# Attention scores from two-part float32r stacks, two heads at a time, with inputs also passed in turned

## The edit

The input list gets `x_cols`, `ctx_cols` and `mask_cols`, which the host lays out with features (keys for the mask) on partitions, and the transposes of the inputs are left out; `x` is still read for the residual. Queries and keys are split into two float32r parts. A stack has 48 rows (three products of parts), 50 with the rows that subtract the maximum. Two stacks, for two key heads, stand in rows 0 to 63 and 64 to 127, and each is multiplied by a matmul of its own, into one of two banks of a pair. Keys are on partitions in both passes. The maximum over keys is taken with a reduction that transposes 32x32 blocks, a transpose on TensorE and a second, small reduction, for each of four groups. A step has 16 beats, each with one pair for the maximum and one for the exponential; there is one pair of banks for each. The attention of a batch begins in beat 8 of the step that takes its maxima. All work is placed by beats in new tables, and `resid` has two buffers. On DRAM scratch the parts are float32, one tensor for each of four groups of queries.

```diff
-PAIRS = [(0, 0), (1, 0), (2, 0), (0, 1), (1, 1), (0, 2)]
-PARTS = 3
-STACK = HD * len(PAIRS)
-MROWS = STACK + PARTS
+HALF = 64
+STACK = 3 * HD
+MROWS = STACK + 2
...
-SLOTS = 32
+PAIRS = 16
+BEATS = 16
+ATTEND_AT = 8
+PV_AT = 10
+PE_WORK = [("mturn3", 16), ("y1.1", 33), ("y1.2", 33), ("y1.3", 34), ("k.0", -13), ("k.1", -13), ("mturn0", 4),
...
+DVE_WORK = [("top3", 16), ("add0", 32), ("turn1", 17), ("scale1", 18), ("back1", 19), ("stats0", 35), ("top0", 4),
+            ("add1", 36), ("turn2", 21), ("scale2", 22), ("back2", 23), ("stats1", 39), ("top1", 8), ("turn3", 25),
+            ("scale3", 26), ("back3", 27), ("top2", 12), ("turn0", 13), ("scale0", 14), ("back0", 15)]
...
-        s1_bank = [stack.enter_context(nc.psum_tensor(f"s1_bank{i}", [P, 512], F32)) for i in range(2)]
-        s2_bank = [stack.enter_context(nc.psum_tensor(f"s2_bank{i}", [P, 512], F32)) for i in range(2)]
+        s1_pair = stack.enter_context(nc.psum_tensor("s1_pair", [P, 2, 512], F32))
+        s2_pair = stack.enter_context(nc.psum_tensor("s2_pair", [P, 2, 512], F32))
...
+            def stack_group(b, par, g):
...
+                for h in range(2):
+                    top = HALF * h
+                    q_src = q_scratch[g].rearrange("a (d h n) l -> a d h (n l)", h=2, n=GROUPS)[:, :, h, :]
+                    q_dst = q_stack[par][:, GROUPS * g:GROUPS * (g + 1), :].rearrange("r n l -> r (n l)").bitcast(F32)
+                    sp.dma_start(q_dst[top:top + 2 * HD], q_src.rearrange("a d m -> (a d) m")).then_inc(stacked[g], 16)
+                    sp.dma_start(q_dst[top + 2 * HD:top + 3 * HD], q_src[0]).then_inc(stacked[g], 16)
...
-            def turn(t, i):
...
+            def score_pair(dst, par, i, height):
+                grp, st, pair = pair_at(i)
+                for h in range(2):
+                    r = slice(HALF * h, HALF * h + height)
+                    last = nc.tensor.matmul(dst[:, h, :], k_stack[par][r, grp, st * P:(st + 1) * P],
+                                            q_stack[par][r, GROUPS * grp + 2 * pair:GROUPS * grp + 2 * pair + 2, :],
+                                            start=True, stop=True)
+                return last
+
+            def scores_for_max(b, par, i):
+                if i % 4 == 0:
+                    pe.wait_ge(stacked[i // 4], STACKED * (b + 1))
+                due(pe, s1_used, PAIRS * b + i)
+                score_pair(s1_pair, par, i, STACK).then_inc(s1_ready, 1)
+
+            def scores(b, par, i):
+                if i % 4 == 0:
+                    pe.wait_ge(max_in[i // 4], 64 * (b + 1))
+                due(pe, exp_done, PAIRS * b + i)
+                score_pair(s2_pair, par, i, MROWS).then_inc(s2_ready, 1)
...
+            def exp_pair(b, i, general):
+                act.wait_ge(s2_masked if general else s2_ready, PAIRS * b + i + 1)
...
+                nc.scalar.activation(probs[:, 2 * (i % 4):2 * (i % 4) + 2, :], s2_pair[:, :, :], ACT.Exp).then_inc(exp_done, 1)
...
-                nc.vector.tensor_reduce(neg_max[:, :, head], tile, AX.X, ALU.max,
-                                        negate=True).then_inc(s1_used, 1)
+                nc.vector.tensor_reduce(tops[:, grp, st, :].rearrange("p (k n) -> p k n", k=2)[:, :, 16 * pair:16 * (pair + 1)],
+                                        s1_pair[:, :, :].rearrange("p k (n r) -> p k n r", r=32), AX.X, ALU.max,
+                                        apply_transpose=True).then_inc(s1_used, 1)
...
+            def top_rows(b, g):
+                n = GRPS * b + g + 1
+                dve.wait_ge(mturn_pe, n)
+                nc.vector.tensor_reduce(neg_max[:, g, :], turn_bank[0:64, 0:2 * P].rearrange("c (t r) -> c r t", r=32),
+                                        AX.X, ALU.max, negate=True).then_inc(top_taken, 1)
...
+                nc.vector.tensor_copy(max_rows[:, g, 0, :], neg_max[:, g, :]).then_inc(top_high, 1)
+                dve.wait_ge(top_high, n)
+                nc.vector.tensor_tensor(max_rows[:, g, 1, :], neg_max[:, g, :], max_rows[:, g, 0, :].bitcast(F32),
+                                        ALU.subtract).then_inc(max_rows_ready, 1)
```

More of the change, by code:

```diff
@@ L87 @@
[L87 to L102, removed]
+BEATS = 16
+ATTEND_AT = 8
+PV_AT = 10
+PE_WORK = [("mturn3", 16), ("y1.1", 33), ("y1.2", 33), ("y1.3", 34), ("k.0", -13), ("k.1", -13), ("mturn0", 4),
[3 rows of a table added]
+ACT_WORK = [("attn0", 16), ("c0", -16), ("c1", -15), ("x0", -14), ("x1", -13), ("attn1", 20), ("k", -10), ("v", -9),
+            ("attn2", 24), ("norm0", 41), ("vturn", -6), ("norm1", 42), ("q0", -5), ("q1", -4), ("attn3", 28),
+            ("q2", -3), ("q3", -2)]
@@ L116, in build, with exists, placed, attended @@
     assert (LT, ST, CH, L, S) == (2, 2, 4, 256, 256) and NB % 2 == 0 and NB >= 6
+    STEPS_BEFORE = range(-2, 2)
+    LOOP_START, LOOP_END = 2, NB - 3
+    STEPS_AFTER = range(NB - 2, NB + 1)
+    def exists(b):
+        return not isinstance(b, int) or 0 <= b < NB
+    def placed(work, t, par, s):
+        for name, k in work:
+            if k % BEATS == s:
+                b = t + 1 - k // BEATS
+                if exists(b):
+                    yield name, b, (par + 1 - k // BEATS) % 2
+    def attended(t, par, s):
+        i = (s - ATTEND_AT) % BEATS
+        k = ATTEND_AT + i
+        b = t + 1 - k // BEATS
+        return (i, b, (par + 1 - k // BEATS) % 2) if exists(b) else None
+    def weighted(t, par, s):
+        if (s - PV_AT) % 2:
+            return None
+        q = (s - PV_AT) % BEATS // 2
+        k = PV_AT + 2 * q
+        b = t + 1 - k // BEATS
+        return (q, b, (par + 1 - k // BEATS) % 2) if exists(b) else None
+    def pair_at(i):
+        return i // 4, i // 2 % 2, i % 2
     with ExitStack() as stack:
@@ L156, in build @@
         attn_parts = [[sb(f"attn_{n}{u}", [P, GRPS, L], F32R) for n in "hl"] for u in range(2)]
-        resid = sb("resid", [P, LT, H])
+        resid = [sb(f"resid{u}", [P, LT, H]) for u in range(2)]
         normed = sb("normed", [P, LT, H])
@@ L186, in build @@
         k_out = sem("k_out")
-        q_out = [sem(f"q_out{g}") for g in range(3)]
-        stacked = [sem(f"stacked{g}") for g in range(3)]
-        max_in = sem("max_in")
+        q_out = [sem(f"q_out{m}") for m in range(CH)]
+        stacked = [sem(f"stacked{g}") for g in range(GRPS)]
+        max_in = [sem(f"max_in{g}") for g in range(GRPS)]
         y_out = sem("y_out")
@@ L221, in build @@
         block = stack.enter_context(nc.Block())
[L223 to L231, removed]
         stage_wq = probs[:, 0:CH, :]
         stage_wo = probs[:, CH:2 * CH, :]
[L236 to L240, removed]
+        stage_wk = resid[0][:, 0, :].rearrange("p (c n) -> p c n", c=CH)
+        stage_wv = resid[0][:, 1, :].rearrange("p (c n) -> p c n", c=CH)
+        SCANS = 8
+        assert NB * L * S == SCANS * P * 2 * H
+        scan_buffer = [probs[:, 4:6, :], probs[:, 6:8, :], normed[:, :, :], resid[1][:, :, :]]
         @block.sync
@@ L255, in stack_group @@
[L255 to L266, removed]
@@ L328, in _ @@
-            sp.dma_start(c_in[:, :, :], rows(ctx_in[0])).then_inc(c_loaded, 16)
+                sp.wait_ge(q_out[g], 16 * (b + 1))
+                sp.sem_inc(sp_passed)
+                due(sp, s2_ready, PAIRS * (b - 2) + 4 * (g + 1))
+                if isinstance(b, int) and b < 2:
+                    sp.sem_inc(sp_passed)
+                    sp.wait_ge(consts, 8)
+                for h in range(2):
[4 more added lines that the diff above has]
+                    sp.dma_start(q_dst[top + 2 * HD:top + 3 * HD], q_src[0]).then_inc(stacked[g], 16)
+                    k_src = k_scratch.rearrange("a (d k) s -> a d k s", k=KVH)[:, :, 2 * g + h, :]
+                    sp.dma_start(k_stack[par][top:top + 2 * HD, g, :].bitcast(F32),
+                                 k_src[0].unsqueeze(0).broadcast_to([2, HD, S])).then_inc(stacked[g], 16)
+                    sp.dma_start(k_stack[par][top + 2 * HD:top + 3 * HD, g, :].bitcast(F32), k_src[1]).then_inc(stacked[g], 16)
@@ new lines, in task @@
+            def task(name, b, par, general):
+                if name == "c":
+                    if isinstance(b, int) and b == 0:
+                        return
+                    due(sp, turned_low, 4 * (b - 1) + 2)
+                    sp.dma_start(full[0][:, :, :], c_cols[b]).then_inc(c_loaded, 16)
+                if name == "x":
+                    if isinstance(b, int) and b == 0:
+                        return
+                    due(sp, turned_low, 4 * b)
+                    sp.dma_start(full[1][:, :, :], x_cols[b]).then_inc(x_loaded, 16)
+                if name == "k_out":
+                    sp.wait_ge(parts_done, 5 * b + 1)
+                    for g in range(GRPS):
+                        sp.sem_inc(sp_passed)
+                        due(sp, stacked[g], STACKED * b)
+                    sp.dma_start(k_scratch.rearrange("a p s -> p a s"), k_parts[:, :, :].bitcast(F32)).then_inc(k_out, 16)
```

(233 more changed lines are left out.)

589 lines of the change are left out of this document (171 added, 418 removed), and 3 rows, old and new, of the table PE_WORK.

## The program it belongs to

```python
q = x @ Wq + bq; k = ctx @ Wk + bk; v = ctx @ Wv + bv
scores = einsum('bkgld,bksd->bkgls', q, k) / sqrt(16) + mask
attn = softmax(scores)
y = einsum('bkgls,bksd->bkgld', attn, v).reshape(b, l, 512) @ Wo + bo + x
return (y - mean(y)) * rsqrt(var(y) + 1e-6) * gamma + beta
```

## The kernel as it stood

| what | value |
|---|---|
| median of 3 runs | 753.13 us (753.01 to 755.2) |
| profiled execution, its own time | 752.07 us |
| span of the profiled execution | 750.0 us |
| TensorE matmuls busy | 667.7 us (89%) |
| VectorE busy | 541.3 us (72%) |
| ScalarE busy | 500.4 us (67%) |
| GpSimd busy | 376.3 us (50%) |
| chain that ended last, TensorE's share | 67% |
| DMA, mean rate | 119 GB/s |

### Its profile

One profiled execution on the slowest core, in us unless ns is written; L12 is line 12 of the kernel. 1 busy time (PEld: TensorE's weight loads), 2 busy tenths in 40 slices (PEclk: granted clock), 3 DMA queues, 4 the chain that ended last, 5 costly groups with the idle time before them and its releaser, 6 DMA issues.

```text
span 750.0 us, 14627 instructions
## 1 busy us (share of the span) xinstructions
PE 667.7 (89%) x4418; PEld 399.9 (53%) x4418; DVE 541.3 (72%) x910; ACT 500.4 (67%) x1031; POOL 376.3 (50%) x412
## 2 busy tenths in 40 slices
PE   5485999989898999989898999989899998989694
PEld 5354646555555656555555656555565656534132
DVE  2574676878878687877868687887868687888444
ACT  5332777676777677676867677676867777656572
POOL 5450426372836546372845546373745547260524
PEclk9776999999999999999999999999999999989798
DMA  9844243453443534453443535353333543431102
GB/s 317 262 148 116 83 121 125 111 163 87 120 127 70 166 100 151 110 161 87 113 126 70 163 97 161 108 156 88 111 108 95 159 101 106 106 110 27 59 1 84
DMA packets 69742, 89.51 MB, mean 119 GB/s; under 512 B 7120, under 2 KB 44496, under 8 KB 69456
## 3 DMA queue, kind: packets, MB, share of 16 engines
q1 hardware_dynamic: 69712, 89.16, 40.9%
HBM read 64.23 MB, written 24.12 MB: 118 GB/s over the span
## 4 chain that ended last, share of the span: by engine, by line
PE 67%; issue 7%; DVE 7%; ACT 7%; DMA 6%; SPq 3%; POOL 2%; ACTq 0%; DVEq 0%; POOLq 0%
PE s_bank L542 13%; PE s_bank L528 13%; PE sum_bank L554 12%; PE bank_b L503 10%; PE bank_c L511 6%; PE bank_a L511 6%; PE bank_a L503 5%; DVE neg_max L813 4%; DMA k_stack<-k_scratch 3%; ACT probs L680 3%; ACT normed L746 2%; DMA q_stack<-in_mask_Bx1xSxS_ff 2%; PE bank_c L495 1%; SPq L264 1%; ACT max_rows L754 1%
## 5 line engine op out<-in xcount | busy, mean ns | idle before, releaser
L813 DVE TENSOR_REDUCE neg_max<-s_bank 128x2 f32<-128x512 f32 x512 | 335.7, 676 | 137.4 <-PE s_bank L528 129.8
L680 ACT ACTIVATE probs<-s_bank 128x512 f32<-128x512 f32 x512 | 288.3, 599 | 135.3 <-PE s_bank L542 131.4
L528 PE MATMUL s_bank<-k_stack,q_stack 96*128 96x256 bf16 x1024 | 195.1, 281 | 39.1 <-DVE neg_max L813 23.3
L542 PE MATMUL s_bank<-q_stack,k_stack 99*128 99x512 bf16 x512 | 188.6, 391 | 8.0 <-DMA q_stack<-max_rows 4.1
L528 PEld LDWEIGHTS s_bank<-k_stack,q_stack 96*128 96x128 bf16 x1024 | 86.6, 99 | 167.1 <-DVE neg_max L813 113.0
L554 PE MATMUL sum_bank<-probs,v_ones 128*32 128x512 f32 x1024 | 137.2, 608 | 10.2 <-ACT probs L680 10.2
L542 PEld LDWEIGHTS s_bank<-q_stack,k_stack 99*128 99x128 bf16 x512 | 47.5, 98 | 79.5 <-ACT probs L680 56.5
L408 POOL TENSOR_TENSOR attn_l<-attn,attn_h 128x256 fp32r<-128x256 f32 x64 | 49.9, 780 | 54.9 <-ACT attn_h L707 54.9
L397 POOL TENSOR_TENSOR q_rest<-q_rest,q_parts 128x256 f32<-128x256 f32 (+1 forms) x48 | 40.1, 835 | 61.3 <-ACT q_rest L690 61.3
L403 POOL TENSOR_TENSOR q_parts<-q_rest,q_parts 128x256 bf16<-128x256 f32 (+1 forms) x48 | 42.6, 887 | 42.2 <-ACT q_parts L701 41.9
L414 POOL TENSOR_SCALAR rstd<-mean_var 128x2 f32<-128x2 f32 (+1 forms) x17 | 3.8, 222 | 113.3 <-DVE mean_var L879 113.3
(11 more groups left out here) (107 smaller groups left out, 1246.5 us busy)
## 6 DMA issues: line engine op xcount, KB each, us to landing
c_in<-in_ctx SPq DMA_DIRECT2D x16, 512.0 KB, 4.2
x_in<-in_x SPq DMA_DIRECT2D x16, 512.0 KB, 5.1
resid<-in_x SPq DMA_DIRECT2D x16, 512.0 KB, 4.2
out_y<-normed SPq DMA_DIRECT2D x15, 512.0 KB, 5.1
q_scratch<-q_parts SPq DMA_DIRECT2D x16, 384.0 KB, 2.7
q_stack<-q_scratch SPq DMA_DIRECT2D x16, 384.0 KB
q_stack<-q_scratch SPq DMA_DIRECT2D x48, 128.0 KB
q_scratch<-q_parts SPq DMA_DIRECT2D x32, 192.0 KB, 2.0
```

The costliest lines, as they stand in the source:

```text
L528: last = nc.tensor.matmul(s1_bank[head % 2][:, lt * S:(lt + 1) * S], q_stack[par][0:STACK, head, lt * P:(lt + 1) * P], k_stack[par][0:STAC ...
L542: nc.tensor.matmul(s2_bank[j % 2][:, :], k_stack[par][0:MROWS, kvh, st * P:(st + 1) * P], q_stack[par][0:MROWS, head:head + 2, :], start=T ...
L680: nc.scalar.activation(probs[:, j % 8, :], s2_bank[j % 2][:, :], ACT.Exp).then_inc(exp_done, 1)
L813: nc.vector.tensor_reduce(neg_max[:, :, head], tile, AX.X, ALU.max, negate=True).then_inc(s1_used, 1)
```

## A guess before measuring

The prediction took VectorE as the new bound at 33 to 35 us a step; with 1 to 2 us for the hand-over, a step is about 36. 15 x 36 + 135 = 675 us, range 630 to 740 eight times in ten.

## On the chip

Slower: a run takes 17.2% more time than it did.

The change made the kernel slower: 883.18 us (881.44 to 884.4, 4 runs) against 754.1 us (the median of four runs of the kernel before), a ratio of 1.1723 with a 95% interval of 1.17 to 1.1746.

A forecast was written before the change was run, and what follows sets the result against it.

The forecast's parts named there:

- the hand-over of the score banks: Each beat passes from TensorE to VectorE and back; mostly hidden by other VectorE work, adding 1 to 2 us a step.
- a lower granted clock in TensorE's gaps: On TensorE, when it has gaps: would push towards slower; no size of its own.
- The row halves: TensorE's 64 score matmuls of 512 columns a step: 14 us one after another, 7 if the halves run side by side.
- TensorE's whole work: All TensorE work in a step: 30 to 37 us, from 38 before.
- VectorE's 33: All VectorE work in a step: 33 to 35 us, the new bound, with about 3 for small maximum rows.
- fill and drain: Time outside the 15 steps: 150 of 750 us before, scaled to 135 for the new kernel.
- the rival: Hand-over not hidden: pair, reduction and other VectorE work in series, 2.76 us a beat, about 797 us; slower had 0.13.
- The reduction of 1024 elements: On VectorE, 16 tiles a step: about 1.21 us each, 19.4 us a step instead of 21.6.
- The old step: One batch in the kernel before: read as 40 us, from 40 exponentials in 50 us and 32 a batch.

## Review

### Why the prediction was wrong

**The main cause.** The kernel became slower because the changed stacks need many more transfers, all issued by SyncE's one queue, in an order that lets urgent ones stand behind others. Per batch the change has 32 transfers for the stacks and 16 for the maximum rows, where the old kernel had 18 and 3. The rows below are of the old kernel, over 16 batches: 144 transfers into the query stacks, 9 a batch (another 144 go into the key stacks), and 48 of maximum rows.

```profile
L262 SPq DMA_DIRECT2D q_stack<-q_scratch x144: 310/416/1089, 26.9 to 676.7; - x144
L314 SPq DMA_DIRECT2D q_stack<-max_rows x48: 552/587/610, 67.6 to 703.3; - x48
```

Eight of the new ones take 4.3 us to issue, so the first group's stack and the last group's maximum rows reach TensorE late, each once per batch; TensorE waited 126.9 us for them, 16.9 before. Moving one group's maximum rows ahead of two stacks in the queue, with nothing else changed, gave 816 us instead of 883. Moving the stacked keys in 4 transfers a batch instead of 16, and earlier, gave 763. With the maximum rows issued from ScalarE's queue as well it was 744 us, against 754 before the change. Halving the bytes of the query stacks gave only 878. So the issuing is the cause, its order and its number, and not the volume. The runs on the keys change their number and their place together; which of the two is worth more stays open.

**The step that failed.** The prediction summed the work of TensorE, VectorE and ScalarE and took a step (the work on one batch) to be the longest of them plus the hand-over of the score banks, about 36 us; measured, a step took 49.1 us. It had no term for the transfers between the scratch memory and the stacks, and so put them at nothing without a reason. The diff showed eight transfers in the helper for each of four groups, and four per group for the maximum rows. At half a microsecond each, about what such a transfer took in the trace of before, that is 24 us of queue per step; one step of the changed kernel showed 24.7. That alone does not fill a step: the order of SyncE's table shows what stands behind what, and so which of them come late.

**The clock.** The prediction named a lower granted clock in TensorE's gaps as a push the other way, and gave it no time. It went with the stalls: after a stall of about 4 us a set of eight weighted-sum matmuls took 1.93 us instead of 1.07, at a granted clock of 0.50 where it had been 1.00. Between the changed kernel and the one with the keys moved early and the maximum rows on ScalarE's queue, the same matmuls were busy for 62.6 us less, as the mean granted clock went from 0.846 to 0.936. Busy time times clock is nearly the same in the two, 583 and 587 us, so the clock explains that difference.

**The row halves.** The prediction left open whether matmuls in the two row halves run side by side. They do: a pair alone, two matmuls of 512 columns, lasted 0.40 us, where one such matmul lasted 0.39 before and two one after another 0.61. But the gain was mis-sized. The prediction took 0.44 us for the two pairs of a beat, a sixteenth of a step: 7 us a step, against 14 one after another. At full clock the next work follows 0.67 us after the two pairs began, 10.7 us a step: half of the gain. TensorE's whole work came to 37 us a step, the upper end of the 30 to 37 that was forecast, and more than VectorE's 33, which was to be the bound.

**Why the best variant still misses the range.** With the keys moved early in few transfers and the maximum rows on ScalarE's queue a step took 40.5 us instead of the 36 forecast, and the kernel 744 us, just outside 630 to 740. TensorE's 37 us would alone give about 692 us (15 steps, and 137 for fill and drain), inside the range. The rest is 3.5 us a step in which TensorE waits: 1.9 for the reduction, as large as the 1 to 2 us that the prediction allowed for the hand-over, 1.4 for query stacks and 0.2 for exponentials. The prediction laid its allowance on VectorE's 34 us or so, not on TensorE's 37.

**VectorE, the ends and the rival.** The reduction of 1024 elements took 1.25 us (1.21 predicted). VectorE was busy 33 of the 49.1 us of a step, as forecast. The old step was read as 40 us; by the stores of the output it was 41.2, so the old fill and drain were about 135 us and not 150. For the new kernel the prediction scaled that 150 down to 135; 883 less 15 steps of 49.1 leave 146. That it came so near is luck, since it scaled down a figure that was too large. The hand-over of the single pair of banks, the rival that was to make the kernel slower at 797 us, was not it: TensorE waited for the reduction 26 us in all, and 40 us once most of the waits for transfers were gone. The chance of 0.13 for "slower" was given to this rival, not to the cause that made it slower.

### What to carry to other kernels

When a change multiplies small transfers, count them per step on each issuing queue, multiply by the issue time in the trace, and read the order of the queue: what is needed next must not stand behind what is needed later, nor behind what is not ready yet. Here a stall of TensorE was paid twice, by the wait and by the slower clock behind it. If a wait for a transfer grows, move the transfer in the queue before cutting its bytes; that tells issuing from moving in one run.

### What the runs showed of the hardware

In the step of the changed kernel that is shown above, a transfer occupied SyncE's queue for 0.3 to 0.7 us, and four transfers of 4 KB each took 2.4 us to issue, although each has only 48 packets (12288 for 256 of them, where they had a queue of their own). Halving the bytes of the query stacks' transfers hardly changed their time in the queue (medians of 388 and 421 ns for the two kinds, 419 and 421 with all bytes). The Trainium skill ("DMA: Bandwidth & Descriptors", "Anatomy of one DMA") puts the sequencer's dispatch at about 50 ns for transfers issued from GpSimd; the queue here, SyncE's, held each transfer several times longer. The same page of the Trainium skill ("Rules for kernel authors") says that spreading transfers over several engines' queues gives no bandwidth and saves only issue time. The gain here fits a saving of issue time: with the keys early, putting the maximum rows on ScalarE's queue took the kernel from 763 to 744 us with the same bytes moved; that it gives no bandwidth no run here tests. ScalarE's queue is not free either. In that run ScalarE's four transfers held it from 406.83 to 409.27 us, and its next instruction began at 409.44, after 1.63 us in which the profile shows nothing that it waited for.

```profile
406.83 2.44 ACTq L636 DMA_DIRECT2D q_stack<-max_rows  x4
409.44 0.47 ACT L653 ACTIVATE q_parts<-work_bank,bias_q 128x256 fp32r<-128x256 f32 x1 [1.63 <-issue]
```
